# Routed expert MLP of a gated two-layer block: first layer feature-major, with expert weights as the stationary operand

**Profiler page.** The page is one execution under the profiler, slowest core; times in us unless marked ns, Lnnn a source line. Parts: engine busy times, 40 slices in busy tenths (PEclk is TensorE's granted clock), DMA queues, the critical chain, the costliest instruction groups (busy, mean ns, idle before and its releaser), DMA issues. The chain is left out here.

```text
span 2259.4 us, 45824 instructions
## 1 busy us (share of the span) xinstructions
PE 1783.1 (79%) x14303; PEld 1166.3 (52%) x14312; DVE 1496.9 (66%) x3057; ACT 1057.3 (47%) x2487; POOL 1002.1 (44%) x1407
## 2 busy tenths in 40 slices
PE   0688888887238879999995999999898999991467
PEld 0344444443124546666663776777666677770223
DVE  4466777665786434444444787777777778776686
ACT  1254545555352212222222666666666666671463
POOL 1644555441372722232315666656665566540005
PEclk9688989898559989999997999999999999995596
DMA  3000000000360011121213232332322223301002
GB/s 103 10 11 6 10 10 10 10 5 2 122 205 1 1 34 54 61 79 60 79 44 88 69 78 74 80 77 71 83 67 66 69 69 80 76 20 39 0 0 75
DMA packets 91474, 118.42 MB, mean 52 GB/s; under 512 B 18464, under 2 KB 60856, under 8 KB 91320
## 3 DMA queue, kind: packets, MB, share of 16 engines
q1 hardware_dynamic: 76216, 90.16, 14.8%
q0 software_dynamic: 8576, 17.87, 2.9%
q10 hardware_dynamic: 6528, 8.39, 1.1%
HBM read 56.40 MB, written 17.90 MB: 33 GB/s over the span
## 5 line engine op out<-in xcount | busy, mean ns | idle before, releaser
L1049 POOL TENSOR_SCALAR a_P<-a_P,a_RS 128x256 f32<-128x256 f32 x512 | 255.5, 499 | 238.7 <-DVE a_RS L1331 209.4
L1218 ACT ACTIVATE a_P<-a_pS,a_NM 128x256 f32<-128x256 f32 x512 | 237.8, 471 | 204.5 <-DVE a_NM L1327 204.0
L803 DVE TENSOR_REDUCE a_M<-a_pS 128x2 f32<-128x512 f32 x256 | 164.3, 684 | 49.5 <-PE a_pS L611 48.0
L1327 DVE TENSOR_REDUCE a_NM<-a_pS 128x2 f32<-128x512 f32 x256 | 174.8, 683 | 30.9 <-PE a_pS L1135 28.0
L1227 ACT ACTIVATE a_PH<-a_pT 128x512 f16<-128x512 f32 x256 | 154.0, 602 | 74.5 <-PE a_pT L1143 64.0
L730 ACT ACTIVATE a_PT<-a_pT 128x512 f32<-128x512 f32 x256 | 138.7, 596 | 99.7 <-PE a_pT L630 99.7
L1337 DVE TENSOR_TENSOR a_PL<-a_pT,a_PH 128x512 f16<-128x512 f32 x256 | 172.5, 674 | 13.9 <-ACT a_PH L1227 13.9
L1143 PE MATMUL a_pT<-g_ident,a_P 128*128 128x128 f32 x1024 | 156.4, 276 | 24.5 <-POOL a_P L1049 24.5
L1143 PEld LDWEIGHTS a_pT<-g_ident,a_P 128*128 128x128 f32 x1024 | 120.3, 142 | 43.0 <-POOL a_P L1049 19.9
L1134 PE MATMUL a_pS<-a_KD,a_QS 128*128 128x256 f16 x512 | 126.4, 274 | 0.0
L1135 PE MATMUL a_pS<-a_KZ,a_QS 128*128 128x256 f16 x512 | 126.2, 274 | 0.0
(11 more groups left out here) (420 smaller groups left out, 5268.6 us busy)
## 6 DMA issues: line engine op xcount, KB each, us to landing
a_KD<-a_KN SPq DMA_DIRECT2D x128, 128.0 KB, 2.3
a_QS<-a_QN SPq DMA_DIRECT2D x128, 128.0 KB, 2.3
mr_stage<-mw SPq DMA_DIRECT2D x24, 512.0 KB, 4.8
ys<-me_yb SPq DMA_DIRECT2D x72, 128.0 KB, 1.7
a_ctxin<-ctxT SPq DMA_DIRECT2D x32, 256.0 KB, 2.8
a_KZ<-a_KN SPq DMA_DIRECT2D x64, 128.0 KB, 2.4
g_X<-x SPq DMA_DIRECT2D x1, 4096.0 KB, 14.9
rows<-mr_row ACTq DMA_DIRECT2D x32, 128.0 KB, 3.7
```

Of the source, the lines that this page charges most:

```text
L803: nc.vector.reduce_max(M[:, :, a, p2], pS[a][:], AX.X).then_inc(s_max.sem, 1)
L1049: last = nc.gpsimd.tensor_scalar(P32[u % 4][:, a, :], P32[u % 4][:, a, :], RS[u % 4][:, a:a + 1], LIFT, ALU.mult, ALU.mult)
L1218: last = nc.scalar.activation(P32[u % 4][:, a, :], pS[u % 2][:, a, :], ACT.Exp, bias=NM[u % 4][:, a:a + 1], accum_out=SM[u % 4][:, a:a + 1])
L1327: nc.vector.tensor_reduce(NM[u % 4][:], pS[u % 2][:], AX.X, ALU.max, negate=True).then_inc(s_max.sem, 1)
```

**Timings so far.**

- time, median of 3: 2245.53 us (2240.78 to 2248.91)
- the profiled execution: its own time, its span: 2261.17 us, 2259.4 us
- granted TensorE clock, mean over the span: 0.903
- busy share of the span: PE, PEld, DVE, ACT, POOL: 79%, 52%, 66%, 47%, 44%
- routed phase: first and last start of h (72 of them): 845.9 and 1179.8 us

**Reference program.**

```python
def _mlp(x, w1, w2, w3):
    h = jax.nn.silu(x @ w1.T) * (x @ w3.T)      # 256 -> 512
    return h @ w2.T                             # 512 -> 256
...
_, indices = jax.lax.top_k(biased, TOPK)
weights = jnp.take_along_axis(original_scores, indices, axis=1)
combine = (jax.nn.one_hot(indices, E, dtype=weights.dtype) * weights[..., None]).sum(axis=1)
y = jnp.zeros_like(xt)
for e in range(E):
    y = y + _mlp(xt, w1[e], w2[e], w3[e]) * combine[:, e:e + 1]
z = _mlp(xt, sw1, sw2, sw3)
return (y + z).reshape(shape)
```

**Patch.** pG and pU now hold 128 features x 128 tokens in each of four column blocks. For each block the 128 x 128 piece of W1 (or W3) of the expert is the stationary operand, its address from the register, and the transposed tokens move, 128 columns. So the first layer has 48 matmuls a step and not 12, each with a quarter of the columns. h comes out with features on the partitions, as the second layer wants it: pH, its four fp32 transposes and their semaphore are gone, and hh and hl are made from h in SBUF. pG and pU get two PSUM buffers each. hh of a tile waits for the second layer of the tile before. The second layer itself stays as it is. Branches that are never taken here (`routed` unset) are removed.

```diff
-    SG, h = s.sb("SG", [P, F0]), s.sb("h", [P, F0])
+    SG, h = s.sb("SG", [P, FK, P]), s.sb("h", [P, FK, P])
     hh, hl = s.sb("hh", [P, FK, P], F16), s.sb("hl", [P, FK, P], F16)
-    pG, pU, pH = s.ps("pG", [P, F0]), s.ps("pU", [P, F0]), s.ps("pH", [P, FK * P])
+    pG, pU = [s.ps(f"pG{i}", [P, FK, P]) for i in range(2)], [s.ps(f"pU{i}", [P, FK, P]) for i in range(2)]
...
                 e = expert(st)
                 for out, W, full, free in ((pG, W1, gate_full, silu_ready), (pU, W3, up_full, h_ready)):
-                    free.wait(pe, st, 0)
-                    three_products(nc, out[:], ah, al, lambda kt: W[0][:, e, kt, :].rearrange("p a n -> p (a n)"),
-                                   lambda kt: W[1][:, e, kt, :].rearrange("p a n -> p (a n)"), KD).then_inc(full.sem, 1)
+                    if not first:
+                        free.wait(pe, st, -1)
+                    for f in range(FK):
+                        last = three_products(nc, out[q % 2][:, f, :],
+                                              lambda kt: W[0][:, e, kt, f * P:(f + 1) * P].rearrange("p a n -> p (a n)"),
+                                              lambda kt: W[1][:, e, kt, f * P:(f + 1) * P].rearrange("p a n -> p (a n)"),
+                                              lambda kt: src[:, 0, kt, :], lambda kt: src[:, 1, kt, :], KD)
+                    last.then_inc(full.sem, 1)
                 if not first:
                     down(st - 1)
-                h_ready.wait(pe, st, 1)
-                hl_ready.wait(pe, st, 0)
-                for k in range(FK):
-                    last = nc.tensor.transpose(pH[:, k * P:(k + 1) * P], h[:, k * P:(k + 1) * P], ident[:])
-                last.then_inc(ht_full.sem, 1)
                 if last_one:
                     down(st)
...
             def step(st, q, turn, first, last_one):
                 gate_full.wait(act, st, 1)
                 h_ready.wait(act, st, 0)
-                nc.scalar.activation(SG[:], pG[:], ACT.Silu).then_inc(silu_ready.sem, 1)
-                ht_full.wait(act, st, 1)
-                nc.scalar.activation(hh[:].rearrange("p k t -> p (k t)"), pH[:], ACT.Copy).then_inc(hh_ready.sem, 1)
+                nc.scalar.activation(SG[:], pG[q % 2][:], ACT.Silu).then_inc(silu_ready.sem, 1)
+                h_ready.wait(act, st, 1)
+                y_full.wait(act, st, 0)
+                nc.scalar.activation(hh[:], h[:], ACT.Copy).then_inc(hh_ready.sem, 1)
...
                 up_full.wait(dve, st, 1)
                 silu_ready.wait(dve, st, 1)
-                ht_full.wait(dve, st, 0)
-                nc.vector.tensor_tensor(h[:], SG[:], pU[:], ALU.mult).then_inc(h_ready.sem, 1)
+                hl_ready.wait(dve, st, 0)
+                nc.vector.tensor_tensor(h[:], SG[:], pU[q % 2][:], ALU.mult).then_inc(h_ready.sem, 1)
                 if not first:
                     result(st - 1, (q - 1) % 4, turn(-1))
                 hh_ready.wait(dve, st, 1)
-                nc.vector.tensor_tensor(hl[:].rearrange("p k t -> p (k t)"), pH[:], hh[:].rearrange("p k t -> p (k t)"),
-                                        ALU.subtract).then_inc(hl_ready.sem, 1)
+                nc.vector.tensor_tensor(hl[:], h[:], hh[:], ALU.subtract).then_inc(hl_ready.sem, 1)
```

More of the change, by code:

```diff
@@ L1783, in mlp_phase @@
     silu_ready, h_ready = s.counter("silu_ready", 1), s.counter("h_ready", 1)
-    ht_full, hh_ready, hl_ready = s.counter("ht_full", 1), s.counter("hh_ready", 1), s.counter("hl_ready", 1)
+    hh_ready, hl_ready = s.counter("hh_ready", 1), s.counter("hl_ready", 1)
     y_full, y_out = s.counter("y_full", 1), s.counter("y_out", 1)
@@ L1876, in step @@
             def step(st, q, turn, first, last_one):
[L1877 to L1886, removed]
+                if first:
+                    xt_transposes(0, 0, 0)
+                if not last_one:
+                    xt_transposes(st + 1, (q + 1) % 4, turn(1))
+                xt_ready.wait(pe, st, 1)
+                src = xt[q % 2]
                 e = expert(st)
                 for out, W, full, free in ((pG, W1, gate_full, silu_ready), (pU, W3, up_full, h_ready)):
-                    free.wait(pe, st, 0)
-                    three_products(nc, out[:], ah, al, lambda kt: W[0][:, e, kt, :].rearrange("p a n -> p (a n)"),
-                                   lambda kt: W[1][:, e, kt, :].rearrange("p a n -> p (a n)"), KD).then_inc(full.sem, 1)
+                    if not first:
[6 more added lines that the diff above has]
+                    last.then_inc(full.sem, 1)
                 if not first:
                     down(st - 1)
-                h_ready.wait(pe, st, 1)
-                hl_ready.wait(pe, st, 0)
-                for k in range(FK):
-                    last = nc.tensor.transpose(pH[:, k * P:(k + 1) * P], h[:, k * P:(k + 1) * P], ident[:])
-                last.then_inc(ht_full.sem, 1)
                 if last_one:
@@ L1945, in step @@
             def step(st, q, turn, first, last_one):
[L1946 to L1951, removed]
+                if first:
+                    xt_copy(0, 0)
+                if not last_one:
+                    up_full.wait(dve, st, 0)
+                    xt_copy(st + 1, q + 1)
                 up_full.wait(dve, st, 1)
                 silu_ready.wait(dve, st, 1)
-                ht_full.wait(dve, st, 0)
-                nc.vector.tensor_tensor(h[:], SG[:], pU[:], ALU.mult).then_inc(h_ready.sem, 1)
+                hl_ready.wait(dve, st, 0)
+                nc.vector.tensor_tensor(h[:], SG[:], pU[q % 2][:], ALU.mult).then_inc(h_ready.sem, 1)
                 if not first:
```

**Effect.** The kernel now needs 6.4% more time.

The change makes the kernel slower: 2389.75 us (2379.54 to 2403.11) beside 2245.97 us (2240.41 to 2254.11) for the kernel before; the ratio is 1.064 (95% interval 1.061 to 1.067). The profiled execution has a span of 2393.8 us, 134.4 more than before. From the first to the last h, 71 steps, the routed phase takes 842.7 to 1310.9 us and not 845.9 to 1179.8, so 468.2 us and not 333.9: those 134.3 us are the whole difference between the two profiled executions. (The medians are 144 us apart; the profiled execution of the kernel before was some 15 us slower than its median.) A step takes 6.59 us where it took 4.70.

What follows compares the result with a forecast made beforehand. TensorE was taken to bound the routed phase: about 3.03 us removed and 2.74 us added a step, net 0.29 us less, about 21 us over 72 steps off 2245.5 us. Predicted 2227 us, range 2212 to 2335.

Steps and rivals of the forecast that it cites:

- Step 1: Routed phase: TensorE bounds it, matmuls busy 293.84 of 300 us, so the sum is its own work a step, times 72.
- Step 2: First layer: 48 added pairs of 128-column matmul and weight load at 0.057 us each, 2.74 us a step.
- Step 3: First layer and transposes of h: 2.6 and 0.43 us removed, net 0.29 us less a step, about 21 us in all.
- Step 4: Before the second layer: the new wait of hh hides, as TensorE has near 3 us of work before needing hl.
- Step 5: First layer: sequencer can't issue register-addressed pairs at 0.057 us; at 0.08 to 0.09 the kernel takes 2305 to 2340; slower 0.40.

**Why the prediction was wrong.**

**The main cause.** The kernel became 144 us slower because TensorE's sequencer, and not TensorE, now sets the length of a step. With weight pieces of 128 x 128 as stationary operands two of every three matmuls bring a new address, and the program works each new address out from the register with one sequencer operation: 40 a step where there were 16. With the expert's number constant, so that these operations and the loads of the number fall away and all 60 matmuls of both layers stay, the kernel took 2212.5 us, 177 us less than the 2389.8 us with them, and 1.2% less than the kernel before timed beside it (2241.9 us). It is not the choice of expert by itself, nor the number of instructions: with the first layer's high weights in place of its low ones every tile still has its own expert, and all pairs and loads stay, but 16 operations a step fall away. That program executes 51007 instructions where the changed kernel executes 52159, 2% fewer, and its step is 28% shorter (4.74 us, not 6.59).

**The sequencer's account.** From the kernels whose TensorE had to wait for its next instruction (the changed kernel and two variants of it):

| kernel | register operations a step | loads a step | step, us |
|---|---|---|---|
| after | 40 | 2 | 6.59 |
| after, second layer without a load of its own | 40 | 1 | 5.86 |
| after, first layer with high weights alone | 24 | 2 | 4.74 |

16 operations make 1.86 us, 0.116 us each; one load, with the bounds check and the arithmetic that come with it, makes 0.74 us. What is left is 6.59 - 40 x 0.116 - 2 x 0.74 = 0.5 us for all the rest, loop, waits and 64 matmuls with their weight loads. Three points fix three terms, so the fit tests nothing; the test is the U stretch (the product with W3) in the changed kernel's own trace: from its first pair at 905.34 us to its last at 907.09 us stand 15 operations, 0.117 us each. Where the account is below TensorE's own work, it should not be seen, and it hardly is: the kernel before has 16 operations and two loads, 0.5 + 1.9 + 1.5 = 3.9 us, below its step of 4.70; the kernel with constant addresses in the first layer alone has 8 operations and one load, 0.5 + 0.9 + 0.7 = 2.1 us, and its step of 4.26 us is TensorE's own work but for 0.06. The account is an estimate: in the program an operation can combine several additions, and the loads bring a few of their own. That operations and loads are the terms is shown by the runs that remove them.

**Step 1, TensorE bounds the phase and the sum is its own work: wrong for the kernel after.** It was right for the kernel before, whose matmuls were busy for 98% of the stretch; with constant addresses in that kernel nothing measurable changed (ratio 1.001, 0.998 to 1.005). But a bound read before says nothing of a resource that the change multiplies. The forecast gave the sequencer no term in the sum and put it into the range, whose upper end of 2335 us was still 55 us too low. In the changed kernel the sequencer's work sets the step: 6.59 us, where the forecast's sum makes 4.70 less 0.29, so 4.4. The trace before had a sign that the forecast did not use, in PE's waits from 880 to 1150 us:

```profile
PE me_pG L99 <- issue: 5.7, 15, 0.4
```

Once in some four steps TensorE already waited up to 0.4 us for its next instruction ahead of G, where a load of the expert's number stands. With constant addresses in that kernel this wait was gone.

**Step 2, 48 pairs at 0.057 us: right for the array, wrong for this program.** That price was read from four token transposes, whose addresses are constants. The array does give it: 0.056 us a pair with constants, over 24 pairs in a row. With the register arithmetic the pairs took 0.081 us (G, the product with W1, 1.94 us for 24) and 0.075 us (U, the one with W3, 1.81 us for 24) in the step read. That is 3.75 us for the first layer and not the 2.74 us of the forecast.

**Step 3, four fp32 transposes less, and a net gain of 0.29 us a step: the saving is real and outweighed.** With constant addresses in both, the step is 4.55 us in the old layout and 4.20 us in the new one, 0.35 us less where 0.29 was forecast. The gain of the new layout exists; 2.4 us of starvation a step lie on top of it.

**Step 4, hh of a tile waits for the second layer of the tile before, and this hides: right.** In the changed kernel TensorE waited for hl only once, for 1.6 us, at the very end of the routed phase. In the one with constant addresses, where TensorE had no other wait to hide it, it was busy for 259.6 of 260 us (860 to 1120 us), and waited for hl once too, for 1.5 us before the last second layer.

**Step 5, the way to the other side: right in kind, too small.** The forecast named the issue of register-addressed pairs, put it at 0.08 to 0.09 us a pair and 2305 to 2340 us, and gave slower 0.40. The pair was at the low end of that, 0.075 to 0.081 us. What was left out is the second half: once the sequencer has no lead, each load of the expert's number stands open too: with one of the two loads a step taken out the kernel took 2330.5 us (a step 5.86 us, not 6.59), and the idle time before the second layer was gone but for 0.2 us. In the step read, against constant addresses: 1.1 us in G and U (3.75 less 2.68), 0.8 us idle before the second layer, 0.4 us idle before pG. The forecast's evidence that it might be fast enough, the restart of a second layer at 0.12 us from one pair to the next, could only bound a pair from above, as it said itself; two operations, 0.23 us, hide behind the three matmuls of 256 columns that they serve, 0.33 us, and not behind three of 128 columns, 0.17 us.

The Trainium skill, page "TensorE: Matmul & The Clock Gate", section "Back-to-back issue gap", gives about 81 ns as the sustained distance of pairs of 128 columns. By it one would take the 0.075 to 0.081 us of the changed kernel for the array's own speed; the runs decide otherwise, as the same pairs with the same weight loads go at 0.056 us once the arithmetic is gone. The Trainium skill, same page, section "Wait — 56ns, not 53.3ns?", has matmuls and weight loads marked as issued straight to the engine, without the sequencer's processor. The account above agrees, with 0.5 us left for all of them. The Trainium skill, page "DMA: Bandwidth & Descriptors", section "Latency and other measured facts", puts the floor of a tensor load at about 600 ns. The load of the expert's number, with its bounds check and arithmetic, cost 0.74 us here where nothing hid it.

**What to carry to other kernels.**

Before cutting matmuls into smaller ones, count the sequencer's work as a resource of its own: register operations (one for each new register-based address) and register loads per step, beside the time of the matmuls that must hide them. Here, by the account, 40 operations at 0.116 us and two loads at 0.74 us were 6.1 us against 4.2 us of matmuls. What helped in the runs is an address used by three matmuls in a row and not by one or two (a step of 4.74 us, not 6.59), and addresses worked out once and kept in registers (4.20 us). Both left out a part of the result, the low weights or the choice of expert, so a whole kernel that keeps the gain was not shown. Busy shares don't show the sequencer, but "issue" as the releaser of PE does.

**What the runs showed of the hardware.**

- A register as the address of a weight load costs nothing measurable by itself: 2211.7 us with addresses kept in registers, 2212.5 us with constants. The arithmetic costs, 0.116 us an operation where nothing hides it.
- Weight loads of 128 x 128 in fp16 show 0.098 us each, but 24 pairs in a row go at 0.056 us. Busy rows of weight loads are thus no sign of a limit: they covered 251 of 260 us in the kernel with constants, with TensorE at its full rate (busy time, 860 to 1120 us; columns: PE, PEld, DVE, ACT, POOL, clock, DMA):

```profile
860.00:1120.00 260.00, 259.60 (x3950) 251.15 (x3949) 131.91 (x247) 83.60 (x132) 89.80 (x128) 1.00 0.25 74
```

- The loss is what the sequencer's work exceeds TensorE's by. Halving the first layer's register operations, with all pairs and loads in place, took 2389.8 us (1.064 of the kernel before) down to 2242.3 us (1.006): the step is 1.86 us shorter, of the 2.39 us that it stood above TensorE's own work. The pairs then go at 0.056 us again and the load ahead of the second layer is hidden; what is left open is a wait ahead of G.
